# The end of a causal attention stage: 0/1 matmuls by halves of the tokens where transfers were, and output steps of an entry ahead of the values product

## What was changed

For the last entry (B-1) the groups' outputs are no longer moved by transfers. Two 0/1 matrices, `spread`, are multiplied with `osb`, and give numerators and repeated sums in PSUM. For groups 12 and 13 this is over all 512 tokens at once; for groups 14 and 15 by halves of 256 tokens, the first half of group 15 ahead of its values products of steps 2 and 3. VectorE inverts the repeated sums (512 or 256 columns on 128 partitions) and multiplies. Projection, residual, norm, transposes, router and stores of the last entry go by halves. The steps of entry B-2 run earlier in the groups of entry B-1 (`EARLY`), its router behind the last output matmuls. On TensorE and ScalarE, `behind` of the other entries moves ahead of `values` (TensorE) and `o_read` (ScalarE) of the same step.

```diff
-            return [(a // AROUND - 1 - n, a % AROUND + n * AROUND) for n in range(2) if 0 <= a // AROUND - 1 - n < B]
+            return [(a // AROUND - 1 - n, a % AROUND + n * AROUND) for n in range(2) if 0 <= a // AROUND - 1 - n < B - 2]
+        EARLY = {"invert": 3, "products": 8, "y0": 9, "y1": 10, "stats": 11, "root": 12, "result": 13, "turn": 14, "router": 15}
+        def last_but_one(i, c, step):
+            return i * KC + c - (B - 1) * AROUND == EARLY[step]
+        def last(i, c, step):
+            return i * KC + c == GROUPS * KC + step
 ...
+        def spread_at(side, n):
+            return spread[:, n, P // 2 * (1 - side):P // 2 * (1 - side) + P]
 ...
             # sync
-                if i > 0:
+                if 0 < i <= (B - 1) * NG:
                     o_move(i - 1)
-            o_move(GROUPS - 1)
             x_store(B - 2)
-            inverses_out(B - 1)
-            inverses_in(B - 1)
             xT_store(B - 2)
-            x_store(B - 1)
-            xT_store(B - 1)
+            (x_store and xT_store of the last entry, each in two halves)
 ...
             # tensor
+            def spread_out(i, first, final):
+                for n, name in enumerate(("num", "den")):
+                    if first:
+                        bank_free(name, 0)
+                    one = pe.matmul(bank(name, 0)[:, :], spread_at(i % 2, n), osb[i % NG][:, :], start=first, stop=final)
+                if final:
+                    one.then_inc(s_sp, 1)
+            def spread_half(i, h, first, final):
+                if first:
+                    bank_free("both", h)
+                for n in range(2):
+                    one = pe.matmul(bank("both", h)[:, n * T // 2:(n + 1) * T // 2], spread_at(i % 2, n), osb[i % NG][:, h * T // 2:(h + 1) * T // 2],
+                                    start=first and n == 0, stop=final, skip_group_check=True)
+                if final:
+                    one.then_inc(s_sp, 1)
+            def ending(i, c):
+                for h in range(2):
+                    if last_but_one(i, c, f"y{h}"):
+                        output(B - 2, h)
+                if last(i, c, -5):
+                    spread_out(GROUPS - 4, True, False)
+                    spread_out(GROUPS - 3, False, True)
+                if last(i, c, -3):
+                    for h in range(2):
+                        spread_half(GROUPS - 2, h, True, False)
+                if last_but_one(i, c, "turn"):
+                    for d in range(DC):
+                        turn(B - 2, d)
 ...
+                    for b, q in before(i, c):
+                        behind(b, q)
+                    if last(i, c, -1):
+                        pe.wait_ge(s_o0, 1)
+                        spread_half(GROUPS - 1, 0, False, True)
                     if i >= 0 and c > 0:
                         values(i, c - 1)
                     elif i > 0:
                         values(i - 1, KC - 1)
                     if c == 0 and -1 <= i < GROUPS - 1:
                         turn_maxima(i + 1)
-                    for b, q in before(i, c):
-                        behind(b, q)
+                    ending(i, c)
             values(GROUPS - 1, KC - 1)
-            for c in range(AROUND + 6):
-                for b, q in before(GROUPS, c):
-                    behind(b, q)
+            pe.wait_ge(s_o, GROUPS)
+            spread_half(GROUPS - 1, 1, False, True)
+            last_output(0)
+            last_output(1)
+            router(B - 2)
+            for h in range(2):
+                last_turn(h)
+                last_router(h)
 ...
             # scalar
+                    if last(i, c, -2):
+                        act.wait_ge(s_pv, (GROUPS - 1) * KC + 2)
+                        act.copy(osb[NG - 1][:, 0:T // 2], pO[:, 0:T // 2]).then_inc(s_o0, 1)
-            o_read(GROUPS - 1)
+            act.wait_ge(s_pv, GROUPS * KC)
+            act.copy(osb[NG - 1][:, T // 2:T], pO[:, T // 2:T]).then_inc(s_o, 1)
 ...
             # vector
+            def last_products(c, h):
+                cols = slice(h * T // 2, (h + 1) * T // 2) if c else slice(0, T)
+                dve.wait_ge(s_sp, c + 1 + h)
+                dve.reciprocal(share[:, c, cols], den_in).then_inc(s_den, 1)
+                dve.wait_ge(s_den, c + h + 1)
+                dve.tensor_tensor(oT[:, c, cols], num_in, share[:, c, cols], ALU.mult).then_inc(s_oT, 1)
 ...
+                    ending(i, c)
+            last_products(1, 0)
+            last_products(1, 1)
+            for h in range(2):
+                last_residual(h)
+            logits_out(B - 2)
+            for h in range(2):
+                last_result(h)
 ...
             # gpsimd, ahead of the second entry's gathers
+            pool.memset(spread[:, :, :], 0.0).then_inc(s_pool, 1)
+            (two affine_selects set the ones)
```

More of the change, by code:

```diff
@@ L960, in combine_attend_out @@
         hide = m.sb("hide", [P, T])
+        spread = m.sb("spread", [P, 2, 3 * P // 2])
         num = [m.sb(f"num{w}", [P, DC, T]) for w in range(2)]
@@ L1015, in combine_attend_out @@
         s_xTo = m.sem("xT_stored")
+        s_spset = m.sem("spread_set")
+        s_o0 = m.sem("last_o_half_read")
+        s_sp = m.sem("last_o_spread")
+        s_den = m.sem("last_sums_inverted")
         c_w = mc.sem("weights_in")
@@ L1075, in combine_attend_out @@
                     ahead_fills(b, r)
+                for b, q in before(i, c):
+                    behind_fills(b, q)
                 if c == 0 and -1 <= i < GROUPS - 1:
                     fills(("maxima", i + 1), s_mc, i + 2)
-                for b, q in before(i, c):
-                    behind_fills(b, q)
-        for c in range(AROUND + 6):
-            for b, q in before(GROUPS, c):
-                behind_fills(b, q)
+                for h in range(2):
+                    if last_but_one(i, c, f"y{h}"):
+                        fills(("y", B - 2, h), nm.s_r, (B - 2) * BT + 2 * (h + 1))
+                if last(i, c, -5):
+                    fills(("num", 0), s_oT, (B - 1) * DC + 1)
+                    fills(("den", 0), s_den, 1)
+                if last(i, c, -3):
+                    for h in range(2):
+                        fills(("both", h), s_oT, (B - 1) * DC + 2 + h)
+                if last_but_one(i, c, "turn"):
+                    for d in range(DC):
+                        fills(("t", B - 2, d), s_xT, (B - 2) * DC + d + 1)
+        END = (s_exp, GROUPS * NST)
+        at_end = {("l", B - 2): (pST[0], END), ("y", B - 1, 0): (pST[1], END), ("y", B - 1, 1): (pST[2], END),
+                  ("t", B - 1, 0): (pS[place[("t", B - 2, 0)] % BANKS], (s_xT, (B - 1) * DC)),
+                  ("t", B - 1, 1): (pS[place[("t", B - 2, 1)] % BANKS], (s_xT, (B - 1) * DC)),
+                  ("l", B - 1, 0): (pST[0], (s_lc, B - 1)), ("l", B - 1, 1): (pST[1], (nm.s_r, (B - 1) * BT + 2))}
         def bank(*name):
-            return pS[place[name] % BANKS]
+            return at_end[name][0] if name in at_end else pS[place[name] % BANKS]
+        def spread_at(side, n):
+            return spread[:, n, P // 2 * (1 - side):P // 2 * (1 - side) + P]
         def turned_in(i):
@@ L1244, in _ @@
                             v_store(sp, n, h)
-            o_move(GROUPS - 1)
             x_store(B - 2)
-            inverses_out(B - 1)
-            inverses_in(B - 1)
             xT_store(B - 2)
-            x_store(B - 1)
-            xT_store(B - 1)
-            sp.wait_ge(s_out, 16 * B)
-            sp.wait_ge(s_xTo, 16 * B)
+            x_last = (B - 1) * T
+            for h in range(2):
+                sp.wait_ge(nm.s_xn, B + h)
+                sp.dma_start(x_out[x_last + h * T // 2:x_last + (h + 1) * T // 2, :].rearrange("(t p) d -> p t d", p=P),
+                             nm.xn[0][:, 2 * h:2 * h + 2, :]).then_inc(s_out, 16)
+            for h in range(2):
+                sp.wait_ge(s_xT, (B - 1) * DC + (h + 1) * DC)
+                sp.dma_start(xT_out[:, :, x_last + h * T // 2:x_last + (h + 1) * T // 2], xT[:, :, h * T // 2:(h + 1) * T // 2]).then_inc(s_xTo, 16)
+            sp.wait_ge(s_out, 16 * (B + 1))
+            sp.wait_ge(s_xTo, 16 * (B + 1))
         @block.tensor
@@ L1258, in bank_free @@
             def bank_free(*name):
+                if name in at_end:
+                    pe.wait_ge(*at_end[name][1])
+                    return
                 n = place[name] - BANKS
@@ new lines, in last_output, with last_turn @@
+            def last_output(h):
+                pe.wait_ge(s_oT, (B - 1) * DC + 2 + h)
+                bank_free("y", B - 1, h)
+                for t in range(2):
+                    for c in range(DC):
+                        one = pe.matmul(bank("y", B - 1, h)[:, t * D:(t + 1) * D], oT[:, c, (2 * h + t) * P:(2 * h + t + 1) * P], wsb[:, c, :],
+                                        start=(c == 0), stop=(c == DC - 1))
+                one.then_inc(s_y, 1)
+            def last_turn(h):
+                pe.wait_ge(nm.s_xn, B + h)
```

(123 more changed lines are left out.)

## The computation

```python
qkv = jnp.einsum('bsd,od->bso', x, w_project)
q, k, v = (qkv[0], qkv[1], qkv[2])                 # [b, head, s, 16]
att = jnp.einsum('bhqd,bhkd->bhqk', q, k) / math.sqrt(HEAD_DIM)
att = jnp.where(causal[None, None, :, :], jnp.float32(-1000000000.0), att)
att = jax.nn.softmax(att, axis=-1)
out = jnp.einsum('bhqk,bhkd->bhqd', att, v)
out = jnp.transpose(out, (0, 2, 1, 3)).reshape(b, s, d)
x = _layernorm(x + jnp.einsum('bsd,od->bso', out, w_out), axis=-1)
router_logits = x @ gate_w.T                       # the experts' part begins with their sum over all tokens
```

## The kernel as it stood

| what | us |
|---|---|
| time, median of three | 1090.05 |
| the profiled execution: own time / span | 1094.57 / 1092.8 |
| TensorE busy in the span | 884.2 (81%) |
| mean granted clock of TensorE, as a share of full speed | 0.873 |
| first column scores of the last group start, in the span | 842.11 |
| last values product ends, in the span | about 857.5 |
| next stage's first instructions | 887.97 |

### One profiled run, no edit

One profiled execution on the slowest core, in us unless ns is written; L12 is line 12 of the kernel. 1 busy time (PEld: TensorE's weight loads), 2 busy tenths in 40 slices (PEclk: granted clock), 3 DMA queues, 4 the chain that ended last, 5 costly groups with the idle time before them and its releaser, 6 DMA issues. The chain is left out here.

```text
span 1092.8 us, 17252 instructions
## 1 busy us (share of the span) xinstructions
PE 884.2 (81%) x5320; PEld 586.4 (54%) x5321; DVE 641.6 (59%) x1546; ACT 464.6 (43%) x1000; POOL 412.1 (38%) x561
## 2 busy tenths in 40 slices
PE   7918999999943399999705789899999639999996
PEld 4603333434332278888503455456565528899995
DVE  3628888898436655555374685867672235544354
ACT  2203776767710533333301155555554225444442
POOL 3831554546410177654075554322222129000000
PEclk9955999999975799999956889899786769999998
DMA  6997545651115656559257968565522346000000
GB/s 198 339 236 135 100 85 97 122 98 50 59 46 223 162 164 183 167 155 145 94 166 229 303 167 245 131 199 132 148 74 72 90 158 198 1 20 19 0 19 19
DMA packets 107217, 143.45 MB, mean 131 GB/s; under 512 B 29872, under 2 KB 69168, under 8 KB 106928
## 3 DMA queue, kind: packets, MB, share of 16 engines
q1 hardware_dynamic: 97120, 110.27, 36.7%
q0 software_dynamic: 7680, 20.98, 8.1%
q10 hardware_dynamic: 2352, 11.39, 3.3%
HBM read 84.67 MB, written 52.95 MB: 126 GB/s over the span
## 5 line engine op out<-in xcount | busy, mean ns | idle before, releaser
L795 DVE TENSOR_REDUCE a_mx<-a_pS 128x2 f32<-128x1024 f32 x128 | 153.0, 1220 | 28.9 <-PE a_pS L612 28.2
L772 ACT ACTIVATE a_pt<-a_pST 128x512 f32<-128x512 f32 x256 | 135.6, 599 | 56.7 <-PE a_pST L627 55.2
L1477 DVE CUSTOM_DVE_ANT_0 a_pS<-a_pS,a_hide 128x128 f32<-128x128 f32 (+3 forms) x256 | 118.8, 516 | 29.7 <-PE a_pS L1267 28.8
L1453 ACT ACTIVATE a_pt<-a_pST 128x512 f32<-128x512 f32 (+3 forms) x256 | 99.3, 438 | 73.9 <-PE a_pST L1279 70.8
L1964 POOL DMA_INDIRECT e_xin<-x,moe_token x96 | 91.0, 948 | 77.3 <-POOLq L1661 35.4
L2210 DVE TENSOR_TENSOR f_h_low<-f_h,f_h_high 128x512 fp32r<-128x512 f32 x64 | 51.6, 807 | 96.6 <-ACT f_h_high L2157 96.6
L1267 PE MATMUL a_pS<-a_k,a_q 96*128 96x128 f32 (+3 forms) x256 | 87.2, 374 | 19.3 <-DMA a_k<-k_parts 11.1
L1279 PE MATMUL a_pST<-a_q,a_k 100*128 100x512 f32 (+3 forms) x256 | 97.9, 406 | 4.5 <-ACT a_pt L1453 4.3
L612 PE MATMUL a_pS<-a_k,a_q 48*128 48x512 f32 x256 | 66.0, 461 | 28.9 <-DMA a_vr<-v 22.1
L1638 POOL TENSOR_SCALAR_AFFINE_SELECT a_pt<-a_pt 128x512 f32<-128x512 f32 x64 | 41.2, 644 | 127.5 <-ACT a_pt L1453 127.4
L1605 POOL DMA_INDIRECT a1c_y<-expert_rows,routed_slots x64 | 62.2, 972 | 55.6 <-POOLq L77 37.4
(11 more groups left out here) (213 smaller groups left out, 1850.4 us busy)
## 6 DMA issues: line engine op xcount, KB each, us to landing
a_q<-q_parts SPq DMA_DIRECT2D x64, 192.0 KB, 4.8
expert_rows<-e_yout SPq DMA_DIRECT2D x24, 512.0 KB, 3.5
a_k<-k_parts SPq DMA_DIRECT2D x32, 192.0 KB, 5.7
moe_gate_up<-gate_up ACTq DMA_DIRECT2D x1, 6144.0 KB, 18.3
a_k<-k_parts SPq DMA_DIRECT2D x16, 384.0 KB, 5.8
q_parts<-p_hi SPq DMA_DIRECT2D x16, 256.0 KB, 4.0
k_parts<-p_hi SPq DMA_DIRECT2D x16, 256.0 KB, 3.7
a_vr<-v SPq DMA_DIRECT2D x32, 128.0 KB, 5.9
```

Source lines behind the costliest of these rows:

```text
L772: act.activation(pt[c][:, j, :], pST[n % 3][:, :], ACT.Exp, scale=SCALE).then_inc(s_exp, 1)
L795: dve.tensor_reduce(mx[i % 2][:, :, p * KC + c], bank("rows", i, k)[:, :].rearrange("p (u t) -> p u t", u=2), AX.X, ALU.max).then_inc(s_mx, 1)
L1453: act.activation(pt[c][:, j, :], pST[n % 3][:, c * P:T], ACT.Exp, scale=SCALE).then_inc(s_exp, 1)
L1477: dve.tensor_tensor_reduce(scores, scores, hide[:, T - (c + 1) * P:T], 1.0, 2 * NEG, ALU.add, ALU.max, mx[i % 2][:, u, p * KC + c:p * KC + ...
```

## Timing with the edit

The kernel now needs 0.85% less time.

The changed kernel takes 1081.09 us (median of 15 runs) beside 1089.71 for the kernel before (15 runs). The ratio is 0.9915, with a 95% interval of 0.9891 to 0.9939: faster by 0.6 to 1.1%. The medians are over all runs, the ratio over the fast ones alone, without one of 1096.27 us of the changed kernel. The profiled execution took 1084.03 us (span 1082.3, mean granted clock 0.887).

A forecast was written before the change was run, and what follows sets the result against it. It took TensorE's pace in the last groups and a serial chain after the last values product as the bounds; 1090.05 - 15 saved + 9 lost = 1084 us, predicted as 1084.5, range 1078.5 to 1090.

The forecast's parts named there:

- two regimes: Whole stretch changed: TensorE sets the pace in the last groups; after the last values product a 30.2 us serial chain.
- some idle time would take up part of it: Last group: idle time absorbs part of the work added to TensorE, leaving 9 us counted as lost.
- Copy, transfers and inversion: Start of the tail: 11.5 us replaced by half a copy, spread and reciprocal, 3.3 us with hand-overs, 8 saved.
- reciprocal of 256 columns: Tail, on VectorE: at most four times 0.55 us, say 1.8.
- one half of the projection: Tail, last entry's output: exposed time falls from 5.16 to 2.0 us, the first half hiding under the reciprocal.
- Norm, transposes and router by halves: End of the tail: halving on a warm TensorE gives about 4 us more, last router half 1.0 to 1.8.
- 9 us lost in the groups: Last groups: net cost of spreads, turns and moved output of entry B-2, after idle time takes up part.
- 7 and up to twice that: Spreads before the last values product: 7 us by the warm product, up to twice that at half clock.
- 1.3 to 2: Turns (transposes) of entry B-2 leave the tail and enter the groups, costing 1.3 to 2 us there.
- The output of the last entry but one: Entry B-2's output only moves, but into the stretch at half clock: 1 to 2 us more.
- the order of the steps: Reordering of entries 0 and 1: worth nothing either way.
- The way to slower: Half clock from 828 us into the tail: added work costs 16, tail shrinks 10, about 1096 us; slower overall given 0.06.

## Review

### Why the prediction was right on the time, and where its steps were off

The main cause of the measured gain (1089.71 to 1081.09 us, ratio 0.9915) is the serial end of the attention stage: from the last copy of the head outputs to the next stage it fell from 30.4 (31.1 in a second profile) to 16.3 us, and 7.0 us of it were given back in the last two groups, 18.4 to 25.4 us at the same full clock, because the 0/1 matmuls and transposes put there are paid by TensorE, which sets the pace there. That is 7.1 to 7.8 us net, a ratio of about 0.993. The difference of the medians, 8.6 us, leaves one or two more, within the interval of the ratio (0.9891 to 0.9939); where they lie wasn't isolated.

Neither half of the idea gains alone. With the 0/1 matmuls but the end kept whole behind the products, the end was 22.7 us and the kernel 1.0005 of before: 7.7 us saved, 7.0 paid. With the halves but the transfers kept, the end was 30.1 us and the kernel 1.0016 of before. A half can only run ahead if its input comes ahead. The transfers, as they are written here, bring both halves of the normalized output at once, after 12.8 us in which TensorE does nothing (transfers by halves of the tokens were not tried). The 0/1 matmuls bring the first half while the second is being inverted, so that one half of the projection is hidden (1.99 us exposed instead of 5.16), and the norm of one half runs beside the projection of the other. Part of that is the clock: two halves at full clock are 4.0 us, so of the 3.2 us saved there 2.0 are overlap and 1.2 come from a projection that no longer starts at the low clock. Seen from the changed kernel, keeping the end whole costs 6.4 us of the end (16.3 to 22.7) and nothing in the groups; about 1 of them comes from the router of the entry before, which then stands ahead of the norm's statistics on VectorE.

Point by point:

- The prediction saw two regimes, TensorE's pace in the groups and a serial chain behind them: right. At the full clock TensorE was busy 15.56 of 18.30 us before and 22.74 of 25.40 after; 7.2 us of work more took 7.0 us more. With the 0/1 matmuls of three of the last four groups made twice, the last two groups took 33.0 us instead of 25.4, 5.2 of it in these matmuls and the rest in a stretch of low clock, and the kernel was at 0.9981 (0.9941 to 1.0021) of before. That some idle time would take up part of it was wrong: TensorE's waits for exp and mask were 2.7 us before and 2.6 after; each step still waits for its own exp. TensorE's groups of instructions in the last two groups of heads, in the kernel before (second profile); busy time, mean ns, then idle time before them:

```profile
L1279 PE MATMUL a_pST<-a_q,a_k 100*128 100x256 f32 (+3 forms) x26 | 7.5, 365 | 2.1 <-ACT a_pt L1453 2.1
L1288 PE MATMUL a_pO<-a_pt,a_v 128*32 128x512 f32 (+3 forms) x64 | 6.0, 445 | 0.6 <-POOL a_pt L1638 0.6
L1298 PE MATMUL a_pS<-a_wo,a_oT 128*128 128x256 f32 x16 | 4.0, 392 | 0.0
```

  The same for the changed kernel:

```profile
L1318 PE MATMUL a_pST<-a_q,a_k 100*128 100x256 f32 (+3 forms) x27 | 8.2, 377 | 2.6 <-ACT a_pt L1563 2.5
L1327 PE MATMUL a_pO<-a_pt,a_v 128*32 128x512 f32 (+3 forms) x64 | 5.8, 443 | 0.0
L1337 PE MATMUL a_pS<-a_wo,a_oT 128*128 128x256 f32 x16 | 4.0, 392 | 0.0
L1371 PE MATMUL a_pS<-a_o,a_spread 128*128 128x512 f32 x8 | 3.7, 605 | 0.0
L1380 PE MATMUL a_pS<-a_o,a_spread 128*128 128x256 f32 x12 | 3.1, 392 | 0.0
L1346 PE MATMUL a_pS<-a_ident,a_xn 128*128 128x128 f32 x8 | 1.1, 279 | 0.0
```

  Its last three lines are what came in, 7.9 us; with overlap, TensorE's busy time in all rose by 7.2.
- Copy, transfers and inversion, 11.5 us, were to become 3.3: right; 11.45 became 3.38. The reciprocal of 256 columns took 1.76 us, where the prediction had at most 2.2 (four times the 0.55 of 64 columns) and said 1.8; the multiplication of as many took 0.42. The Trainium skill, "VectorE: DVE Perf Modes", section "First, the fixed hardware budget", says that the reciprocal is an iterated divide with a repeat count of 8; the trace agrees in kind, at four times the multiplication.
- Only one half of the projection was to stay exposed, at 2.0 us instead of 5.16: right, 1.99.
- Norm, transposes and router by halves, on a TensorE that stays at full clock, were to give about 4 us more: this term was mis-sized. Behind the projection it was 12.4 us (875.53 to 887.97) and is 10.5 (865.12 to 875.59), 2.0 less. TensorE did not stay at full clock: it waited 0.95 us for the norm of the first half, did the transposes (0.66 us, still at 0.97), and from 868.5 us to the end its granted clock was 0.50. So half a router, 8 matmuls, took 1.85 us, the rate of the whole one before (3.55 for 16), where the prediction had 1.0 to 1.8. The second transposes also stood behind the first router on TensorE: their input was ready at 869.13 us, and they began at 870.93. And the chain that ends the stage grew a step: the last store, not the last logits, released the next stage, 0.4 us later than the logits alone would have. The multiplication by the inverted sums, which the prediction left out, gave 0.9 back (1.29 to 0.42). So 14.1 saved where 15 was written.
- The prediction counted 9 us lost in the groups; 7.0 were. The 0/1 matmuls took 6.8 us, where it had 7 and up to twice that, and the transposes 1.1, where it had 1.3 to 2. The output of the last entry but one, which it let cost 1 to 2 us more, took 4.0 us before and after. It took the half clock of one profile for a property of the place and priced part of the added work by it. In both profiles of the changed kernel and in the second of the kernel before, the same groups ran at the full clock.
- That the order of the steps is worth nothing: right as far as can be measured, 0.9985 (0.994 to 1.003) with the order alone changed.
- The way to slower, a clock that stays at one half through the last groups into the tail, was in neither of the two profiles of the changed kernel.

The two errors, 1 us too much saved and 2 us too much lost, went opposite ways, so part of them cancelled, which is luck: the net gain is 6 us in the prediction and 7.1 to 7.8 in the stretches. The predicted 1084.5 us and the measured 1081.1 differ by 3.4, of which the terms explain 1 to 2, and the time lies in the range.

### What to carry to other kernels

Work moved ahead of a serial end is not free when it lands on the engine that sets the pace there: price it in full, and ask what it makes possible behind it. Splitting an end in halves pays only if the first half's input really comes earlier; look for the step that releases both halves at once, and take it away first. And before a stretch of two traces is compared, compare its granted clock: here 24.06 against 25.35 us hid a true 18.4 against 25.4.

### What the runs showed of the hardware that was not expected

TensorE fell to half its clock while it was busy, at a place that changed from one execution to the next: in the second profile of the kernel before it was at 0.58 from 805 to 810 us, busy 4.96 of 5.00 us, and at 1.00 in the last groups. In the first profile of the kernel before, by stretch:

```profile
824.00:826.00 2.00, 2.00 (x16) 1.02 (x14) 1.79 (x8) 1.25 (x4) 0.43 (x1) 0.88 0.84 259
826.00:828.00 2.00, 2.00 (x10) 1.65 (x7) 1.23 (x5) 0.60 (x3) 0.20 (x1) 0.50 0.20 40
828.00:832.00 4.00, 4.00 (x15) 1.81 (x14) 3.20 (x8) 1.58 (x5) 1.05 (x3) 0.50 0.35 111
832.00:836.00 4.00, 4.00 (x22) 1.54 (x21) 0.00 (x0) 3.43 (x9) 1.01 (x2) 0.50 0.01 3
836.00:840.00 4.00, 3.90 (x17) 1.41 (x14) 0.00 (x0) 1.32 (x4) 1.25 (x3) 0.50 0.44 167
840.00:844.00 4.00, 4.00 (x16) 2.12 (x16) 0.00 (x0) 1.92 (x7) 0.64 (x1) 0.50 0.00 0
844.00:846.00 2.00, 2.00 (x12) 1.06 (x12) 0.00 (x0) 1.67 (x4) 0.64 (x1) 0.50 0.00 0
846.00:848.00 2.00, 2.00 (x6) 1.64 (x5) 0.00 (x0) 0.00 (x0) 0.00 (x0) 0.50 0.19 70
848.00:850.00 2.00, 1.93 (x6) 1.21 (x5) 0.69 (x1) 0.83 (x3) 0.00 (x0) 0.64 0.00 0
850.00:854.00 4.00, 3.70 (x21) 2.28 (x20) 0.82 (x2) 1.51 (x6) 0.64 (x1) 1.00 0.01 4
```

From 826 to about 848 us the granted clock was 0.50 (1.2 GHz), with TensorE busy all but 0.1 us up to 848; from 824 to 826 us it was 0.88, and from 850 us on 1.00 (2.4 GHz). The durations agree: the first output half of entry B-2, at 844.97 us, took 3.78 us, the second, at 851.08, took 1.99. What lowered the clock there stays open. The Trainium skill, "TensorE: Matmul & The Clock Gate", section "What's actually happening", says that the default state is throttled and that activity releases the throttle; with the transfers put back the tail agrees with it (0.54 in a stretch of 12.7 us in which TensorE did nothing). The stretch above does not, and the measurement decides: a busy TensorE can run at half clock, and a stage's time in one profile can be off by 5.7 us (24.06 and 18.37) for it.
